# Three opening idle matmuls in place of fourteen, and the opening of the output projection moved behind the second attended half

**Trace summary.** How to read it: one execution, slowest core, us unless ns; L and a number is a source line. 1 busy time by engine, 2 the same in 40 slices (tenths; PEclk the granted TensorE clock), 3 DMA queues, 4 the chain that set the end, 5 groups by cost and what they waited for, 6 DMA issues and landing times.

```text
span 124.1 us, 3564 instructions; the slowest of 8 cores (122.9 to 124.1 us)
## 1 busy us (share of the span) xinstructions
PE 114.4 (92%) x1350; PEld 91.3 (74%) x1350; DVE 85.8 (69%) x286; ACT 56.9 (46%) x161; POOL 52.9 (43%) x89
## 2 busy tenths in 40 slices
PE   6999999989999999999999998999999976999940
PEld 2375756747868899999989864877676865999940
DVE  0209999469447766554678549838968799999992
ACT  4002324343255598874857365154790722443300
POOL 8100399999402979999635300001013364000011
PEclk9999999999999999999999999999999999999998
DMA  3899999999800000000000000000000000000001
GB/s 89 195 218 310 320 349 331 331 350 343 317 32 5 3 3 5 0 5 0 0 5 0 0 5 3 0 5 0 3 5 0 0 0 0 5 0 3 5 0 42
DMA packets 2481, 10.21 MB, mean 82 GB/s; under 512 B 408, under 2 KB 1056, under 8 KB 1568
## 3 DMA queue, kind: packets, MB, share of 16 engines
q1 hardware_dynamic: 2464, 9.98, 25.5%
HBM read 9.84 MB, written 0.13 MB: 80 GB/s over the span
## 4 chain that ended last, share of the span: by engine, by line
PE 82%; DVE 12%; issue 2%; POOL 1%; POOLq 1%; ACT 0%; DVEq 0%
PE bank L404 8%; PE bank L415 8%; PE bank L407 7%; PE bank L647 7%; PE bank L408 6%; PE bank L409 6%; PE bank L547 5%; PE bank L661 5%; PE bank L704 5%; PE bank L696 3%; PE bank L419 3%; PE bank L530 3%; PE bank L422 2%; PE bank L428 2%; PE bank L442 1%
## 5 line engine op out<-in xcount | busy, mean ns | idle before, releaser
L1195 POOL TENSOR_TENSOR wmix<-wmix 128x512 f16<-128x512 f32 (+1 forms) x24 | 23.8, 997 | 0.9
L1213 POOL TENSOR_TENSOR rstd<-ve,half 128x1 f32<-128x1 f32 x8 | 4.7, 585 | 44.4 <-DVE ve L883 44.4
L407 PE MATMUL bank<-x,wmix 128*128 128x128 f16 x128 | 23.4, 219 | 0.0
L408 PE MATMUL bank<-x,wmix 128*128 128x128 f16 x128 | 23.3, 219 | 0.0
L409 PE MATMUL bank<-x,wmix 128*128 128x128 f16 x128 | 23.3, 219 | 0.0
L415 PE MATMUL bank<-idle 128*128 128x256 f16 x122 | 18.4, 274 | 0.0
L1209 POOL TENSOR_TENSOR h<-h 128x256 f16<-128x256 f32 x16 | 10.6, 672 | 12.4 <-ACT h L810 12.4
L415 PEld LDWEIGHTS bank<-idle 128*128 128x128 f16 x122 | 11.5, 100 | 2.8 <-issue 1.5
L407 PEld LDWEIGHTS bank<-x,wmix 128*128 128x128 f16 x128 | 12.8, 100 | 0.4
L408 PEld LDWEIGHTS bank<-x,wmix 128*128 128x128 f16 x128 | 12.5, 98 | 0.2
L409 PEld LDWEIGHTS bank<-x,wmix 128*128 128x128 f16 x128 | 12.5, 98 | 0.0
(11 more groups left out here) (194 smaller groups left out, 253.9 us busy)
## 6 DMA issues: line engine op xcount, KB each, us to landing
wmix<-in_wmix SPq DMA_DIRECT2D x7, 1024.0 KB, 18.5
watt<-in_watt SPq DMA_DIRECT2D x1, 900.0 KB, 19.8
watt<-in_watt SPq DMA_DIRECT2D x1, 584.0 KB, 8.0
watt<-in_watt SPq DMA_DIRECT2D x2, 256.0 KB, 5.0
head<-in_head SPq DMA_DIRECT2D x1, 192.0 KB, 3.1
cs<-in_ctx SPq DMA_DIRECT2D x1, 128.0 KB, 4.2
out<-head SPq DMA_DIRECT2D x2, 64.0 KB, 1.5
head<-in_head SPq DMA_DIRECT2D x1, 93.5 KB, 3.5
```

The source lines that it names most:

```text
L407: mm(out, left(0), right(0), start=first, stop=False, skip_group_check=check)
L408: mm(out, left(0), right(1), start=False, stop=False, skip_group_check=check)
L1195: g.tensor_tensor(wmix[:, 1, at], wmix32[:, at], wmix[:, 0, at], ALU.subtract).then_inc(*lo_by_pool.done(n))
```

**Timings so far.**

| | before |
|---|---|
| time, median of 3 runs | 126.11 us (125.9 to 126.32) |
| profiled execution, its own time | 125.91 us |
| span of its slowest core (core 0) | 124.1 us |
| spans of the eight cores | 122.9 to 124.1 us; core 1 123.1 us |
| PE busy | 114.4 us (92%) |
| DVE busy | 85.8 us (69%) |
| ACT busy | 56.9 us (46%) |
| POOL busy | 52.9 us (43%) |
| chain that ended last, by engine | PE 82%, DVE 12%, issue 2%, POOL 1% |
| idle matmuls in the streams (`f`) | 122, 18.4 us busy |
| time of DMA traffic | the first 34 us or so |

**Reference program.**

```python
# x: (32, 64, 128), ctx: (32, 64, 128)
x = norm(x + L0_attn(x))              # one head, rope on q and k
x = norm(x + L0_xattn(x, ctx))        # 16 heads, "m0" in the kernel
x = norm(x + L0_ffn(x))               # one-head attention, then 8 experts, gates by softmax
x = norm(x + L1_attn(x))              # 16 heads, "m1"
x = norm(x + L1_xattn(x, ctx))        # 16 heads, gelu, two norms, "m2"
x = norm(x + L1_ffn(x))               # 8 experts, top-2 gates

def sixteen_heads(q, k, v, Wo, bo):
    attn = softmax(q @ k.T / sqrt(8)) # per head
    return (attn @ v) @ Wo + bo
```

**Change tried.**

`WARM` goes from 14 to 3. In the 16-head attentions, the bias and the residual that open the output projection's accumulation come one step after `attend(1)` instead of right after `attend(0)`; this is one more step in each of the six attentions. The four strings of merged orders are other ones: the counts of all steps of the streams stay as they were, except the six additional ones on TensorE and the idle matmuls `f`, of which there are 97 where there were 122. The thirteen steps between the first two of tile 0 on TensorE are idle ones (eleven before).

```diff
-WARM = 14
+WARM = 3
...
 TENSOR = (
-    "0fffffffffff00c1df0fff0cd10cf0d010ff1wffffw01ff000fffff01ff011f1f0www1010110w01w10wwwg10011000010100010001100h0100010010"
-    "01100001111011000011111011011011111111011000fff1ff010ff1ffffff0fff0f101101fff01ffff1f00ffff1fff1ffffff10fff0ffff1ffffff1"
-    "1f1ffffffffffffffffffffffff1ffff01ffffffg00fff00001001h10110101110111010110101")
+    "0fffffffffffff00cd1f0fff0cd1f0c01001ffff1fff0dfff00f0w00w10f1fff1ff0ww0010w0wwwww01100g111010010000001001100100010010001"
+    "h00000001100111110110110111111011010001011011111f01110ffffff0f1fff10100f01ff11f1100ff10fffff1ffffffffffffffff1fff1fff01f"
+    "00g111f1100fffffffffff101000fffff000101h1011110111111110101")
 SCALAR = (
-    "0c0d10c0d01w0w010110010101w01g1g010001001whw01001w00w0h1110001110011011011w1100110100w011100111001w1101g00001h01g110h110"
-    "1101")
+    "0dc100c00d1001w01w0100001g10g010010011000w10010hww00h0101110101011w11w001w1011011w00111w001100111100g1100110g01h0111h011"
+    "1011")
 VECTOR = (
-    "00w0c0dc1d100101ww00110010101wwg0g100101001101000h0101h0100101001011101011101111010010100111010011001011001g1010g1g0gg10"
-    "gg0h1hhgh1h1hghghgh01h001h010101101101011010101")
+    "00w0c01c1d001dw010w000101w0g00w1g0100100110001100h100h1001001011010101110110110111010101100100101001011gg0g1g01g1g01g01g"
+    "10g1gg1000h1h0h1hh0hh1hh1h0h1101110111010110101")
 POOL = (
-    "cwwwwwdwwwwwwwwwwwwwwwd0www0w0ww0w10wcw01ww0w10w1w1w111ww00101w1ww01")
+    "cwwwwwwwwwwwdwdwwwwwwww0ww0w0wwww00wwww0w001w11wcw111ww11www00011101")
...
                 attend(0)
+                UNUSED[i] = "a"
+                yield
+                attend(1)
+                UNUSED[i] = "x"
+                yield
                 with_bias(at_bank("b", i), f"m{m}o")
                 if m < 2:
                     mm(at_bank("b", i), xT[:, i], kc[:, K_ID:K_ID + P], start=False, stop=False)
-                UNUSED[i] = "a"
-                yield
-                attend(1)
-                UNUSED[i] = "x"
                 yield
                 pe.wait_ge(*dve_did[i].after("la" if m == 2 else f"m{m}.o"))
                 transpose(at_bank("c", i), zs[:, i] if m == 2 else os_[:, i].rearrange("p h d -> p (h d)")).then_inc(*pe_did[i].done(f"m{m}.oT"))
```

More of the change, by code:

```diff
@@ L556, in mha @@
                 attend(0)
-                with_bias(at_bank("b", i), f"m{m}o")
-                if m < 2:
-                    mm(at_bank("b", i), xT[:, i], kc[:, K_ID:K_ID + P], start=False, stop=False)
                 UNUSED[i] = "a"
@@ L563, in mha @@
                 UNUSED[i] = "x"
+                yield
+                with_bias(at_bank("b", i), f"m{m}o")
+                if m < 2:
+                    mm(at_bank("b", i), xT[:, i], kc[:, K_ID:K_ID + P], start=False, stop=False)
                 yield
```

**Forecast.** The prediction took TensorE to bound the kernel, busy for 92% of the span. From 126.1 us it took 0.6 for the opening and 1.5 for the attentions, giving 124.0 us, range 122.0 to 126.2.

**After the run.** New time over old: 0.960, so faster.

The kernel after takes 120.98 us (median of 4 runs, 120.73 to 121.46) beside 126.05 us for the kernel before (4 runs, 125.9 to 126.32): a ratio of 0.960, with a 95% interval of 0.9562 to 0.9638. It is 5.1 us faster, more than the forecast 2.1 us, and outside the range of 122.0 to 126.2 us.

What follows compares the result with a forecast made beforehand.

Steps and rivals of the forecast that it cites:

- The opening: Kernel start: three idle matmuls instead of fourteen let the first projection start earlier; 0.3 to 1 us gain, counted as 0.6.
- The hole: TensorE's idle gap at the start, some 2 us; after it the rise to 2.4 GHz can come later.
- The attentions: Six attentions: bias and residual leave the chain between attended halves, at most 3.4 us; with fewer idle matmuls counted 1.5.
- VectorE's serial tails stay: In the attentions' term: VectorE's serial tails remain, one reason to count only 1.5 us.
- The merged orders: 25 fewer small idle matmuls, 2.7 us of occupied engine; risk of new waits, with slow clock about 127 us; slower 0.15.
- TensorE bounds this kernel: Whole kernel: TensorE is busy for 92% of the span and the chain of waits runs through it for 82%.

**Why the prediction was wrong.**

The way was right, the size was not: 124.0 us was forecast with a range of 122.0 to 126.2, and 120.98 was measured. The largest single cause of the gain, as priced in the old orders, is one that the forecast missed: it lies in the merged orders, and there in GpSimd's. In the kernel before its last three splits of second-layer weights (128x512, 1.15 us each) ran beside VectorE's last norms and blocked three of its operations, which took 1.24, 1.17 and 0.95 us. With those three splits put early, and one cast of ScalarE that they need, the operations took 0.35, 0.35 and 0.23 us and the kernel 2.1 us less (126.12 to 123.98). The forecast put this at nothing. Three parts, put into the kernel before one by one, make 1.0 us (opening), 1.5 us (bias and residual behind the second half, and fewer idle matmuls) and 2.1 us (splits); put in together they take it to 121.30 us, 4.8 of the 5.1 us.

- **The opening, forecast at 0.6 us.** Three opening idle matmuls in place of fourteen gave 1.0 us alone, and 0.8 in the new orders (121.80 us with fourteen, 120.98 with three). The mechanism was right: the first tile waited for idling, its projection starts at 6.8 us in place of 8.4 on core 0, and it pays a part back since its first matmuls run at 1.2 GHz (421 ns against 275). The size was a little low. The hole was smaller than forecast: TensorE stood still for 1.1 us and not some 2, since the first transpose started at 3.7 us and not at 4.4.
- **The attentions, forecast at 1.5 us** for the shorter chain and the idle matmuls together. In the old orders that is what they gave: 0.7 us for the new place of bias and residual alone, and 1.5 us (126.12 to 124.58) with 21 idle matmuls taken out as well, some of which had stood between VectorE's result and its transpose. In the new orders the term was too small: there the new place took the kernel from 124.56 to 121.80 us, 2.8 us.
- **"VectorE's serial tails stay": the step that failed.** The forecast took the last norms as fixed because no operation of them was changed. They lost 2.1 us by a change of GpSimd's order. The operations of 1.24 and 1.17 us, each beside a split that had started less than 0.1 us earlier, stood in the trace of the kernel before. A mean of 500 ns over the eight norms of one shape was the hint, as six of them take some 350 ns.
- **The merged orders** were counted as 25 idle matmuls fewer and otherwise as a risk. That tile 0 runs further ahead in them was not forecast either: it opens its second mixture 14.6 us before tile 1 on core 0, where it was 5.9. Whether this brings anything as a whole is not clear of the noise: the old orders without that lead, with the three parts above, took 121.30 us, 0.3 above the kernel after.
- **"TensorE bounds this kernel"** was read from a share of 92%. The share is the same after (92%), and it counts idle matmuls as work. In the stretch that held the 2.1 us, from 98.8 to 104.3 us, the chain ran through VectorE.

The parts depend on one another, so the shares above are those in the old orders. In the new ones, those of the kernel after, the same 5.1 us fall out otherwise: the orders alone, with the old place and the old opening, gave 1.5 us, the place then 2.8 and the opening 0.8. The orders alone have the splits early too, and still gave less than the 2.1 us that early splits gave in the old ones; why was not taken apart. What tile 0's lead is worth inside the new orders stays open as well. With its second mixture held back behind tile 1's last attention the kernel took 128.36 us, 7.4 more; even two cores whose clock stayed full took 5.0 us more (124.1 and 124.2 us against 119.1), so the clock is not the main part, but tile 1 was delayed by the held steps too, by 5.9 us at the norm that opens its second mixture.

**What to carry to other kernels.**

Before a serial tail is called fixed, compare each operation in it with the same operation elsewhere in the trace: one that takes three times as long is probably waiting, and the timeline of the other engines at that moment shows for whom. Idle matmuls are sized to a wait; when the wait changes, take as many out, or they can keep a part of what was gained (here 0.8 of 1.5 us). Where an order is searched anew together with a change, price them apart, since a busy share of TensorE that includes fillers cannot tell what either of them will bring.

**What the runs showed of the hardware.**

**VectorE is blocked by GpSimd for a whole instruction.** A subtraction of GpSimd on 128x512 in SBUF (1.15 us) that starts first holds a VectorE operation until it has ended (each of the three ended 0.03 to 0.15 us behind its split): 1.24 us for a 128x128 operation with two inputs in SBUF (0.35 alone), 1.17 for a 128x128 tensor_scalar (0.35 alone), 0.95 for one on 8 columns (0.23 alone). A tensor_reduce at 102.78 us, in the stretch of two splits (101.61 to 103.88 us), kept its 0.15 us. The Trainium skill, SBUF — State Buffer, section "Who interferes with whom", says that the two engines share a port pair that whoever issues first holds for the whole instruction, that tensor_scalar and operations with two SBUF inputs can take it, and that a tensor_reduce never does. The trace agrees in all four operations. The first norm shows the same beside another GpSimd operation: in the kernel before its tensor_scalar takes 0.77 us from 14.07 us, beside a multiplication of GpSimd (128x512, 1.04 us from 13.72), and 0.76 or 0.77 us on cores 0 and 1 of every other run.

**The clock after a hole.** With three opening matmuls TensorE did nothing from about 2.6 to 3.7 us, and the first projection at 6.8 us still ran at 1.2 GHz (421 ns a matmul, 275 later). In the run with the held mixture, 1.38 us of work in 3 us on core 2 was followed by a granted clock of 0.51 over 5 us, and 0.80 over the next 5; on core 7 as little work, 1.16 us in the same 3 us, was followed by 1.00. So the same hole costs the clock on one core and not on another. The Trainium skill, TensorE: Matmul & The Clock Gate, section "What's actually happening", knows two levels, 1.2 and 2.4 GHz; a stretch at 0.51 and one at 0.80 fit as means over them. At the opening the granted clock of the windows reads 1.00 while the same matmul takes 634 and then 379 ns (core 1 of the kernel before), so there the durations have to be read, not that column.
